# Query and value biases taken out of the per-tile projections of an attention and expert kernel

## What was changed

The program works on x normalised, whose columns sum to nearly zero. The host puts the query bias in row 0 of the query weights (where channel 0 stood) and sends the old row 0 apart, as `q_first`. The kernel sets column 0 of the normalised x to 1 and subtracts the old row 0 from all other rows of the query weights and of the gate; TensorE spreads that row over the partitions. The value bias, which softmax weights that sum to 1 pass through unchanged, is multiplied by the output weights in turn 1 and added to the output bias. The key bias stays, as a matmul of 256 columns before the last of its six; the output bias stays as it was. The four weight matrices are split one by one and no longer in pairs, in the order k, q, v, output. In the turns from the third on VectorE finds the maxima ahead of x's low part. The numbers of `warm` matmuls change in the first turns.

```diff
-    bias_hl = sb("bias_hl", [P, 4, DG], F32R)
+    bias_hl = sb("bias_hl", [P, 2, DG], F32R)
...
+        sp.dma_start(first_row, q_first).then_inc(first_row_loaded, 16)
         sp.dma_start(wp_f[:, 0:WQK], w_proj[:, 0:WQK]).then_inc(w_loaded[0], 16)
...
-            act.activation(xn[:, t.par, :], x1[:, t.at, :], ACT.Identity, bias=shift[:, t.ln1, 0:1],
+            act.activation(xn[:, t.par, 1:D], x1[:, t.at, 1:D], ACT.Identity, bias=shift[:, t.ln1, 0:1],
...
+            split_hi(3)
+
+        split_hi(1)
+        ctx_hi(t)
+        act.wait_ge(pool_setup, SETUP_POOL_FIRST)
+        ln1_norm(t)
+        act.wait_ge(dve_setup, SETUP_DVE_SUB)
         split_hi(0)
-        ctx_hi(t)
-        ln1_norm(t)
-        split_hi(1)
+        split_hi(2)
...
+            dve.wait_ge(mean_ready, 2)
+            dve.wait_ge(w_loaded[0], 16)
+            setup(dve.tensor_tensor(proj_f(0), proj_f(0), w_sub[:, :, 0:D], ALU.subtract))
...
+        def join_value_bias():
+            dve.wait_ge(fold_ready, 2)
+            dve.tensor_tensor(o_bias, o_bias, mo_bank[:, v_cols], ALU.add).then_inc(gate_done, 1)
...
-            if tile(0).live:
+            if tile(0).live and tile(0).n < 2:
                 xt_lo(tile(0))
...
             if tile(2).live:
                 neg_max_lo(tile(2))
+            if tile(0).live and tile(0).n >= 2:
+                xt_lo(tile(0))
...
-            project(dst, ct_h[:, t.par], ct_l[:, t.par], slice(KM, VM + 1), D)
+            three(dst, ct_h[:, t.par, 0, :], ct_l[:, t.par, 0, :], wp_h[:, kv, 0, 0:D], wp_l[:, kv, 0, 0:D], True, False)
+            pe.matmul(dst, c_h, wp_h[:, kv, 1, 0:D], start=False, stop=False)
+            pe.matmul(dst, c_h, wp_l[:, kv, 1, 0:D], start=False, stop=False)
             if t.first:
                 pe.wait_ge(dve_setup, SETUP_DVE_BIAS)
-            add_bias(dst, slice(KM, VM + 1), D).then_inc(S["k_projected"], 1)
+            pe.matmul(dst[:, 0, :], ones_row[:, :], bias_hl[:, 0, 0:D], start=False, stop=False)
+            pe.matmul(dst, c_l, wp_h[:, kv, 1, 0:D], start=False, stop=True).then_inc(S["k_projected"], 1)
...
-            project(qp_bank[:, 0:DG], xt_h[:, t.par], xt_l[:, t.par], QM, DG)
-            if not t.first:
-                end_project_q()
...
-            add_bias(qp_bank[:, 0:DG], QM, DG).then_inc(S["projected"], 1)
+            project(qp_bank[:, 0:DG], xt_h[:, t.par], xt_l[:, t.par], QM, DG, True).then_inc(S["projected"], 1)
...
+        def value_bias():
+            pe.wait_ge(w_loaded[1], 16)
+            v_col = mo_bank[:, v_cols]
+            for n in range(KC):
+                for c in range(KC):
+                    pe.matmul(v_col[:, n:n + 1], proj_f(3)[:, c, n * P:(n + 1) * P], v_bias[:, c, 0:1],
+                              start=c == 0, stop=c == KC - 1)
+            for c in range(KC):
+                ins = pe.matmul(v_row, v_bias[:, c, :], proj_f(3)[:, c, :], start=c == 0, stop=c == KC - 1)
+            ins.then_inc(fold_ready, 1)
...
-                warm(av_bank, {1: 6, 2: 8, 3: 3}[i])
+                warm(av_bank, {1: 7, 2: 5, 3: 3}[i])
...
-            if i == 1 or i == 2:
+            if i == 1:
+                value_bias()
+            if i == 2:
                 warm(av_bank, 4)
...
-                end_project_q()
                 gate_fold()
...
+            if i == 1:
+                gate_const()
...
+        def spread_first_row():
+            pe.wait_ge(first_row_loaded, 16)
+            pe.wait_ge(dve_setup, SETUP_DVE_ROW)
+            for c in range(KC):
+                ins = pe.matmul(w_sub[:, c, :], row_to[:, c, :], first_row, start=True, stop=True)
+            ins.then_inc(mean_ready, 1)
```

More of the change, by code:

```diff
@@ L80, in need, with build @@
     eng.wait_ge(sem, value)
-def build(nc, x, ctx_t, w_proj, w_out, w_exp, w_gate, bias, norm_q, norm_k, out):
+def build(nc, x, ctx_t, w_proj, q_first, w_out, w_exp, w_gate, bias, norm_q, norm_k, out):
     sorted_rows = nc.dram_tensor("sorted_rows", (ROWS, ROW), F32, kind="Internal").ap()
@@ L86, in build, with build_in @@
     with ExitStack() as stack:
-        build_in(nc, stack, x, ctx_t, w_proj, w_out, w_exp, w_gate, bias, norm_q, norm_k, out,
+        build_in(nc, stack, x, ctx_t, w_proj, q_first, w_out, w_exp, w_gate, bias, norm_q, norm_k, out,
                  sorted_rows, expert_out)
-def build_in(nc, stack, x, ctx_t, w_proj, w_out, w_exp, w_gate, bias, norm_q, norm_k, out,
+def build_in(nc, stack, x, ctx_t, w_proj, q_first, w_out, w_exp, w_gate, bias, norm_q, norm_k, out,
              sorted_rows, expert_out):
@@ L115, in build_in @@
     ones_row = sb("ones_row", [P, P], F32R)
-    bias_hl = sb("bias_hl", [P, 4, DG], F32R)
+    bias_hl = sb("bias_hl", [P, 2, DG], F32R)
     wp_h = sb("wp_h", [P, 4, KC, DG], F32R)
     wp_l = sb("wp_l", [P, 4, KC, DG], F32R)
-    gate_in = sb("gate_in", [P, KC * NE + KC], F32)
+    gate_in = sb("gate_in", [P, KC * NE + KC + 2 * KC], F32)
     gate_c = sb("gate_c", [P, KC, NE], F32)
@@ L188, in build_in @@
     k_norm = row[:, 1, 0, 0:D]
-    bias_f = row[0:2, 0, :, 0:D]
+    bias_f = row[0:2, 0, 0:2, 0:D]
     wo_in = row[:, 1, 2:4, 0:D]
@@ L193, in build_in @@
     o_bias = gate_in[:, KC * NE:KC * NE + KC]
+    v_bias = gate_in[:, KC * NE + KC:].rearrange("p (c r) -> p c r", c=KC)
     def words(t, pattern):
@@ L199, in build_in, with proj_f @@
     KP_END = D + 4 * KX + 4 * 2 * P
+    first_row = late[0:2, KP_END:KP_END + DG]
+    row_to = late[0:2, KP_END + DG:KP_END + DG + KC * P].rearrange("r (c n) -> r c n", c=KC)
+    gate_q = late[:, KP_END + DG + KC * P:KP_END + DG + KC * P + KC * NE].rearrange("p (c e) -> p c e", c=KC)
+    def proj_f(m):
+        return wp_f[:, m * KC * D:(m + 1) * KC * D].rearrange("p (c n) -> p c n", c=KC)
     HS_FREE = 6
@@ L256, in build_in @@
     mean_cols, fold_cols, o_cols = slice(0, NE), slice(NE, NE + KC * NE), slice(D, DG)
+    v_cols = slice(NE + KC * NE, NE + KC * NE + KC)
     def flat(t):
@@ L267, in build_in @@
     bias_loaded, norms_loaded, gate_w_loaded = sem("bias_loaded"), sem("norms_loaded"), sem("gate_w_loaded")
+    first_row_loaded = sem("first_row_loaded")
     wo_loaded = sem("wo_loaded")
@@ L324, in build_in @@
     row_max = mo_bank[:, DG + NE:DG + NE + NH]
+    v_row = bank[0:2, 4, 0:D]
+    w_sub = bank[:, 4:6, 0:DG]
     block = stack.enter_context(nc.Block())
[L328 to L333, removed]
+    SETUP_POOL = 22
+    SETUP_POOL_FIRST = 6
+    SETUP_DVE = 21
+    SETUP_DVE_ROW = 10
+    SETUP_DVE_SUB = 11
+    SETUP_DVE_QK = 16
+    SETUP_DVE_V = 17
+    SETUP_DVE_BIAS = 19
     SETUP_DVE_ONES = 8
+    GATE_ROWS, GATE_ROW_READ, GATE_DONE = 5, 8, 12
     WQK = 2 * KC * D
@@ L343, in _ @@
         sp.dma_start(gate_in[:, :], w_gate).then_inc(gate_w_loaded, 16)
+        sp.dma_start(first_row, q_first).then_inc(first_row_loaded, 16)
         sp.dma_start(wp_f[:, 0:WQK], w_proj[:, 0:WQK]).then_inc(w_loaded[0], 16)
         sp.dma_start(ctx_in[:, 0, :], ctx_t[0:P, :]).then_inc(ctx_loaded[0], 16)
-        sp.dma_start(bias_f, bias.rearrange("r (m d) -> r m d", m=4)).then_inc(bias_loaded, 16)
+        sp.dma_start(bias_f, bias.rearrange("r (m d) -> r m d", m=2)).then_inc(bias_loaded, 16)
         sp.dma_start(wp_f[:, WQK:2 * WQK], w_proj[:, WQK:2 * WQK]).then_inc(w_loaded[1], 16)
@@ L605, in _ @@
         setup(pool.memset(ones_b[:, :], 1.0))
+        setup(pool.memset(xn[:, :, 0:1], 1.0))
         assert done[0] == SETUP_POOL_FIRST, done[0]
@@ L747, in v_copy @@
             else:
-                act.wait_ge(dve_setup, SETUP_DVE)
+                act.wait_ge(dve_setup, SETUP_DVE_ONES)
             act.copy(v_sb[:, t.par, :, :, 0:HD],
@@ L817, in turn, with split_hi @@
                 softmax_exp(tile(2))
[L820 to L823, removed]
+        def split_hi(m):
+            act.wait_ge(w_loaded[m // 2], 16)
+            act.copy(wp_h[:, m, :, 0:D], proj_f(m)).then_inc(w_hi_ready, 1)
         t = Tile(0, 0)
@@ L829, in bias_parts @@
             act.wait_ge(bias_cleared, 1)
-            act.copy(bias_hl[0:2, :, 0:D], bias_f).then_inc(bias_parts_ready, 1)
+            act.copy(bias_hl[0:2, 0, 0:D], bias_f[:, 0, :]).then_inc(bias_parts_ready, 1)
             act.wait_ge(pool_setup, SETUP_POOL_FIRST)
-            act.activation(bias_f, bias_f, ACT.Copy, scale=zero_one[:, 1:2]).then_inc(bias_parts_ready, 1)
+            act.activation(bias_f[:, 0, :], bias_f[:, 0, :], ACT.Copy, scale=zero_one[:, 1:2]).then_inc(bias_parts_ready, 1)
+            split_hi(3)
[4 more added lines that the diff above has]
+        act.wait_ge(dve_setup, SETUP_DVE_SUB)
         split_hi(0)
-        ctx_hi(t)
-        ln1_norm(t)
-        split_hi(1)
+        split_hi(2)
         def last_rows(s):
@@ L922, in after @@
             dve.wait_ge(dve_setup, done[0])
-        bias_h4 = bias_hl[0:2, :, 0:D]
+        k_bias_h, o_bias_h = bias_hl[0:2, 0, 0:D], bias_hl[0:2, 1, 0:D]
         dve.memset(bias_hl[:, :, :].bitcast(F32), 0.0).then_inc(bias_cleared, 1)
@@ L936, in _ @@
```

(123 more changed lines are left out.)

## What the kernel has to compute

```python
# x, ctx: (64, 64, 256), float32; 16 heads of 16; 8 experts, 2 for each row
h = layernorm(x)
q = rms_norm(h @ q_w.T + q_b, norm_q_w)
k = rms_norm(ctx @ k_img_w.T + k_img_b, norm_k_img_w)
v = ctx @ v_img_w.T + v_img_b
a = concat over heads of softmax(q k^T / 4) v
x = x + a @ o_w.T + o_b
h2 = layernorm(x)
e1, e2 = top 2 of softmax(h2 @ gate_w.T), their weights scaled to a sum of 1
x = x + sum over e in (e1, e2): weight_e * w2[e] (silu(w1g[e] h2) * (w1u[e] h2))
```

## The kernel as it stood

| What | Value |
| --- | --- |
| Median time | 451.15 us |
| Profiled execution: its own time, and its span | 451.35 us, 449.5 us |
| TensorE matmul busy | 422.8 us (94%) |
| VectorE busy | 365.0 us (81%) |
| ScalarE busy | 296.7 us (66%) |
| GpSimd busy | 279.0 us (62%) |
| Mean granted clock of TensorE | 0.988 |

### Its profile

How to read it: one execution, slowest core, us unless ns; L and a number is a source line. 1 busy time by engine, 2 the same in 40 slices (tenths; PEclk the granted TensorE clock), 3 DMA queues, 4 the chain that set the end, 5 groups by cost and what they waited for, 6 DMA issues and landing times.

```text
span 449.5 us, 15232 instructions
## 1 busy us (share of the span) xinstructions
PE 422.8 (94%) x4413; PEld 378.5 (84%) x4413; DVE 365.0 (81%) x1283; ACT 296.7 (66%) x871; POOL 279.0 (62%) x476
## 2 busy tenths in 40 slices
PE   7899999999999999998999998999899999998980
PEld 2668988988989888897898886899799999987980
DVE  7648789898998998988989788788766666887993
ACT  4555777777777777776777764676666766665760
POOL 6764457687776777776777756577644544543551
PEclk9999999999999999999999999999999999999995
DMA  7234343444433433333334333526644445799985
GB/s 219 103 99 113 109 122 116 143 138 141 117 89 100 125 93 107 101 94 107 97 100 122 88 89 98 155 93 189 204 143 142 129 134 181 231 290 276 304 263 184
DMA packets 55818, 64.62 MB, mean 144 GB/s; under 512 B 9775, under 2 KB 49210, under 8 KB 55738
## 3 DMA queue, kind: packets, MB, share of 16 engines
q1 hardware_dynamic: 45034, 42.73, 34.3%
q0 software_dynamic: 6480, 16.85, 10.3%
q10 hardware_dynamic: 4224, 4.06, 2.7%
HBM read 32.73 MB, written 23.14 MB: 124 GB/s over the span
## 4 chain that ended last, share of the span: by engine, by line
PE 75%; DMA 7%; issue 7%; DVE 4%; POOL 3%; SPq 3%; ACT 1%; POOLq 0%; DVEq 0%; ACTq 0%
PE bank L1504 12%; PE bank L1506 11%; PE bank L1505 11%; PE bank L1567 6%; PE bank L1555 4%; PE bank L1514 3%; DMA expert_out<-probs,late 3%; PE bank L1628 3%; PE bank L1624 3%; PE bank L1626 3%; PE bank L1625 3%; PE bank L1532 3%; PE bank L1539 2%; PE bank L1774 2%; POOL sorted_rows L561 2%
## 5 line engine op out<-in xcount | busy, mean ns | idle before, releaser
L651 POOL DMA_INDIRECT expert_out<-probs,late x71 | 70.0, 986 | 65.6 <-ACT probs L873 60.8
L561 POOL DMA_INDIRECT sorted_rows<-row,place_i x64 | 68.3, 1067 | 34.9 <-POOL row L553 22.1
L1504 PE MATMUL bank<-we_h,xt_h 128*128 x142 | 52.0, 366 | 2.4 <-DVE xt_l L1413 2.4
L762 ACT ACTIVATE probs<-bank 128x1024 f32<-128x1024 f32 x32 | 32.9, 1027 | 23.5 <-PE bank L1628 23.5
L1506 PE MATMUL bank<-we_h,xt_l 128*128 x142 | 45.8, 322 | 0.0
L1505 PE MATMUL bank<-we_l,xt_h 128*128 x142 | 45.8, 322 | 0.0
L853 ACT ACTIVATE xn<-bank 128x176 f32<-128x176 f32 x71 | 22.6, 318 | 27.4 <-PE bank L1506 27.0
L1413 DVE TENSOR_TENSOR xt_l<-bank,xt_h 128x256 fp32r<-128x256 f32 x71 | 29.9, 423 | 12.5 <-ACT xt_h L847 11.5
L1013 DVE TENSOR_REDUCE bank<-bank 128x16 f32<-128x1024 f32 x32 | 39.1, 1223 | 1.1 <-PE bank L1555 1.1
L1423 DVE SCALAR_TENSOR_TENSOR probs<-xn,late,bank 128x176 f32<-128x176 f32 x71 | 27.9, 394 | 12.2 <-ACT xn L853 12.0
L1628 PE MATMUL bank<-neg_max_t,head_of 128*128 128x128 bf16 x256 | 35.2, 219 | 0.0
(11 more groups left out here) (236 smaller groups left out, 1560.3 us busy)
## 6 DMA issues: line engine op xcount, KB each, us to landing
late<-sorted_rows SPq DMA_DIRECT2D x71, 129.0 KB, 2.5
we_f<-w_exp SPq DMA_DIRECT2D x32, 152.0 KB, 2.3
v_bd<-v_sb SPq DMA_DIRECT2D x128, 34.0 KB
ctx_in<-ctx_t SPq DMA_DIRECT2D x32, 128.0 KB, 2.3
qp<-q_hl SPq DMA_DIRECT2D x128, 32.0 KB, 1.9
x<-x SPq DMA_DIRECT2D x13, 256.0 KB, 2.9
row<-expert_out SPq DMA_DIRECT2D x6, 512.0 KB, 4.9
qp<-expert_out SPq DMA_DIRECT2D x6, 512.0 KB, 5.7
```

What stands on the lines that cost most here:

```text
L561: pool.indirect_dma_start(sorted_rows, bass.IndirectOffsetOnAxis(ap=place_i[:, t.slot // 2, k, t.par:t.par + 1], axis=0), row[:, k, t.slot ...
L651: pool.indirect_dma_start(expert_out, bass.IndirectOffsetOnAxis(ap=hs(r)[:, D:D + 1].bitcast(U32), axis=0), y_sb[:, r % YRING, :], None, b ...
L1504: pe.matmul(dst, a_h, b_h, start=start, stop=False)
```

## Expected

The prediction took TensorE to bound nearly the whole attention stage. From 451.15 us it took 6.8 us for 29 turns of 0.235 us and 0.5 us for the setup, giving 443.8 us, range 441.3 to 446.8.

## On the chip

Change in run time: -1.6%.

The changed kernel takes 442.39 us, the median of four runs (441.28 to 445.28); the kernel before, beside it, took 451.0 us. The medians lie 8.6 us apart; the ratio of the fast runs (those not lengthened by a lower granted clock), on which the comparisons here rest, is 0.9841, with a 95% interval from 0.9804 to 0.9877: 7.2 us less (5.5 to 8.8). The profiled execution took 441.49 us and has a span of 439.7 us.

What follows compares the result with a forecast made beforehand.

Steps and rivals of the forecast that it cites:

- TensorE bounds the stage: Attention stage: TensorE is busy for 169.41 of 170 us at a granted clock of 1.00, VectorE has 148.55 us of work.
- Every column saved comes off the time: Each attention turn: half the k and v bias (0.115 us) and all of q's (0.12 us) go, 0.235 us less.
- the order of VectorE's work has no share in the sum: Attention turns: maxima first gives their transpose more room and x's low part less; no us were counted for it.
- The proviso that the others keep up: Attention stage: saved columns count if other engines keep up; VectorE's 21 us idle in 170, some 1 us a turn, loses a quarter.
- The strongest way to a slower kernel: Query projections wait for x's later low part and VectorE becomes the bound: 0.35 us more a turn, about 455 us; slower 0.03.
- 0.5 us less in the setup: Setup and turn 0: narrower bias split and gate constant moved to turn 1, against weights about half a microsecond later; 0.5 us off.
- a value bias that adds nothing in turn 1: Turn 1: the value bias work takes the place of warm matmuls and adds about nothing.
- 29 turns counted: Of 32 tiles, the first two or three turns are not bound by TensorE's own work; 29 turns give 6.8 us.

## Looking back

### Why the prediction was right, and which step was not

The forecast was 443.8 us, faster; the kernel took 442.39 us. The main cause of the gain is that TensorE, which bounds the attention stage, streams 520 columns less for each tile: with those columns put back as zeros, and all else of the change kept, the kernel took 449.37 us against 449.45 us of the kernel before (ratio 0.9982, 0.9952 to 1.0013). A third of the gain in a turn, 0.08 of 0.235 us, comes out only because VectorE's order was changed along with them.

**TensorE bounds the stage.** Held: it is busy for 169.41 of 170 us before and for 168.64 after, at a granted clock of 1.00 in both.

**Every column saved comes off the time, 0.235 us in a turn, and the order of VectorE's work has no share in the sum.** The number is right for the whole change: undisturbed turns fell from 8.07 to 7.835 us in the mean. The step is wrong in what it gives to whom. With the columns alone taken out of the kernel before, turns fell only to 7.915 us and the time by 4.8 us (ratio 0.9894); with the old order put back into the changed kernel, turns were again 7.915 us and the ratio 0.9898. The new order without the saved columns left turns at 8.07 us. So the columns bring 0.155 us with either setup as long as the order is old, the order alone brings nothing, and both bring 0.235. Over 30 turns 0.08 us would be 2.4 us; the traces of the changed kernel with the new and the old order lie 2.7 us apart there, single waits included. That the sum came out all the same is luck to this extent: the full 0.235 us needed the new order, to which the sum gives no share.

**The proviso that the others keep up.** I tested it with VectorE's idle time, 21 us of 170. That was the wrong test: VectorE's work fitted, but one of its results, though ready ahead of its use, came too late to cost nothing. Taking the value bias out brings TensorE 0.115 us sooner to the transpose of the scores' negated maxima, which VectorE finds. Before, they lay ready 0.25 us ahead of the weight load of that transpose; with the saved columns and the old order it was 0.13 us, and the next weight load then started 0.09 us behind in place of 0.01. That this late load is how the 0.08 us of a turn are lost is seen in the traces turn by turn (the next matmul starts 0.12 us behind that transpose in place of 0.04); why TensorE starts it late is not shown. Finding the maxima ahead of x's low part makes it 0.47 us.

**The strongest way to a slower kernel: x's low part comes too late.** It didn't happen. In a typical turn of the changed kernel it ended at 139.01 us, the first weight load of the query projection started at 139.16 and its first matmul at 139.20. But 0.15 us ahead of that load is all the room that the new order leaves there, where the old one left 1.8. In one turn of the run with the output bias joined later, it was 0.11 us, and the load came 0.10 us behind the one ahead of it in place of 0.01.

**0.5 us less in the setup, and a value bias that adds nothing in turn 1.** The first isn't shown, and the second did not hold. The first k transpose came 0.61 us sooner, but across the traces it lies between 15.95 and 17.12 us with the new setup and at 16.38 and 16.97 us with the old. Turn 1 took 8.46 us in place of 8.14; in three traces with the new setup it took 8.42 to 8.65 us, in two with the old 7.93 and 8.14. Moving the seven small VectorE instructions that join the output bias behind the scaling of k and q made it 7.92 us, and turn 2 9.33 us in place of 7.31: this work isn't free in either place. With the old columns put back, setup and order together were worth 0.8 us (from 2.2 us less to 0.6 us more).

**29 turns counted.** The traces don't tell it from 30: 20 of the 30 turns behind the first show the shorter lengths, the first six of the 30 gave 0.66 us in all in place of six times 0.235, and single waits blur the rest. Of the 9.8 us between the two profiled spans, 1.5 us lie behind the last k transpose, where the program is the same. That part took from 175.9 to 179.9 us in five of the traces and 182.1 us in the sixth, so it says nothing of the change.

### What to carry to other kernels

Where one engine is full, count the columns that it loses, and then look at each wait that the faster engine now reaches sooner: it is the slack of the single result that decides, not the other engine's idle share. A saving and a change of order may be worth more together than the sum of what each brings alone, so test them in both combinations. And a wait can cost time without showing as idle time of the engine (with the saved columns and the old order TensorE was busy for 50.00 us of the 50 from 150 to 200 us, and each turn was still 0.08 us longer): compare the period of the loop, and the starts of neighbouring weight loads.

### What the runs showed of the hardware that I had not expected

A wait of TensorE's weight loads costs nothing in one case and 0.08 us in the other, with the same name in the profile: 0.27 us of idle time between its loads ended by the negated maxima before the change, at the same 8.07 us a turn as with the old columns and the maxima found early, and 0.16 us with the saved columns and the old order, where each turn lost 0.08. The name says what came last, not what it cost.

A VectorE cast of 2 x 256 took 0.28 us, and 0.83 us beside a GpSimd instruction of 128 x 256 with two inputs; it ended 0.14 us after that one. The Trainium skill (SBUF — State Buffer, SBUF: two separate sides) describes a pair of ports that GpSimd and some of VectorE's instructions hold in turn, each for its whole instruction. This pair of instructions agrees with it. The 0.28 us were measured beside a GpSimd instruction too, a power of 128 x 2 that took 0.74 us and held nothing up; taken at its span in the profile, this measurement goes against holding the ports for the whole instruction, and it decides.

Single transfers of q were slow to issue: 0.59 us in the median of 128, but up to 1.78 us before and 1.83 us after. One of 1.71 us, just ahead of the turn of 9.41 us before, began at 200.86 us and landed 3.8 us later; TensorE, idle for 1.19 us, began the scores that read it at 204.75. Such turns come in some traces and not in others, and blur differences of a few us between single profiles.
